# An adaLN block with a ternary FFN: output stores and elementwise work moved on ScalarE, rounding of W2 moved from GpSimd to VectorE

## The diff under test

The |W1| sums of ScalarE are divided otherwise among the halves of the gate stage; squares come after later column groups; the affine of tile 1 comes one pair earlier. ScalarE starts the first 16 output stores, between its signs of W2. VectorE rounds W2: eight items in the last four pairs of FFN1, eight between the quantisings of tile 1, sixteen after the first four output evictions. TensorE takes the sum of |W2| after pair 12, not 11. W1 is rounded by GpSimd as before.

```diff
-ABS_MID = {2: 2, 3: 3, 4: 2, 5: 3, 6: 4}
-ABS_END = {1: 3, 3: 5, 5: 4}
+ABS_MID = {2: 2, 4: 2, 6: 2}
+ABS_END = {1: 3, 3: 8, 4: 2, 5: 7}
...
@@ sync_program
         for i in range(23, 32):
-            if i in (23, 24, 25, 27, 28, 30):
-                store_out(stored)
-                stored += 1
             load_item(item_tern(1, i))
-        for n in range(stored, 16):
-            store_out(n)
...
@@ gpsimd_program
         for d in range(KC):
-            for i in range(4):
-                tern_round(1, 4 * d + i)
             if d >= 1:
                 store_w2q(d - 1)
...
@@ tensor_program
-            if p == 11:
+            if p == 12:
                 E.wait_ge(sBv, 3)
                 abs_sum(1)
...
@@ scalar_program
+        def store_out(n):
+            t, d = F2ORDER[n]
+            E.wait_ge(sO2, n + 1)
+            E.dma_start(out=out_img[d][:, t * NT:(t + 1) * NT],
+                        in_=OT[n % 2]).then_inc(sOD[n % 2], 16)
...
+            if p == 4:
+                h2_affine(5)
             for n in range(6 + 3 * p, min(9 + 3 * p, 32)):
                 tern_sign(0, n)
-            if p == 5:
-                h2_affine(5)
...
-        for n in range(16, 32):
+        for n in range(16, 24):
             tern_sign(1, n)
+        store_out(0)
+        store_out(1)
+        for n in range(24, 28):
+            tern_sign(1, n)
+        store_out(2)
+        store_out(3)
+        for n in range(28, 32):
+            tern_sign(1, n)
+        for n in range(4, 11):
+            store_out(n)
         scale_evac(4, BS1[0], B127X)
+        store_out(11)
...
@@ vector_program
-            when = (5, 6, 7, 9, 10, 11, 15, 15)
+            when = (5, 6, 7, 9, 10, 11, 13, 14)
...
+        def tern_round(i):
+            n = item_tern(1, i)
+            if i == 0:
+                E.wait_ge(sTm, 32)
+            ring_wait(E, n)
+            E.tensor_scalar(ring_slot(n), ring_slot(n), WSI[:, 1:2], MAGIC, ALU.mult,
+                            ALU.add).then_inc(sTm, 1)
...
             if p == 12:
                 w_scale(1)
+                E.wait_ge(sWsc, 2)
+            if p >= 12:
+                for i in range(2 * p - 24, 2 * p - 22):
+                    tern_round(i)
         ffn1_rest(1)
         combine(3, MX)
         scales(3, 1)
         for k in range(8):
             h_quant(1, 3, k)
+            tern_round(8 + k)
+        for j in range(40, 44):
+            mod_col(j)
         var(6)
-        for j in range(40, 48):
+        for j in range(44, 48):
             mod_col(j)
         gb_columns()
         for n in range(16):
             out_evac(n)
-            if n in (4, 5):
-                h2_norm(6, n - 4)
-            if n == 6:
+            if n < 4:
+                for i in range(16 + 4 * n, 20 + 4 * n):
+                    tern_round(i)
+            if n in (5, 6):
+                h2_norm(6, n - 5)
+            if n == 7:
                 h2_max(6)
                 combine(4, LMX)
```

More of the change, by code:

```diff
@@ L417, in sync_program @@
             load_item(n)
-        stored = 0
         for i in range(23, 32):
-            if i in (23, 24, 25, 27, 28, 30):
-                store_out(stored)
-                stored += 1
             load_item(item_tern(1, i))
-        for n in range(stored, 16):
-            store_out(n)
         for d in range(4):
@@ L456, in gpsimd_program @@
         E.dma_start(out=wide(xt(3), KC), in_=wide(xL[3], KC)).then_inc(sX[3], 16)
-        def tern_round(m, i):
-            n = item_tern(m, i)
+        def tern_round(i):
+            n = item_tern(0, i)
             ring_wait(E, n)
-            E.wait_ge(sWsc, m + 1)
-            E.tensor_scalar(ring_slot(n), ring_slot(n), WSI[:, m:m + 1], MAGIC,
+            E.wait_ge(sWsc, 1)
+            E.tensor_scalar(ring_slot(n), ring_slot(n), WSI[:, 0:1], MAGIC,
                             ALU.mult, ALU.add).then_inc(sTm, 1)
@@ L469, in gpsimd_program @@
         for i in range(32):
-            tern_round(0, i)
+            tern_round(i)
             if i == LEAD - 1:
@@ L816, in scalar_program @@
                     squares(1, 1, xt(1, 4, 4))
-                if t in (1, 2) and s == 0 and i in (0, 2):
-                    if i == 0:
+                if t in (1, 2) and s == 0 and i >= 2:
+                    if i == 2:
                         E.wait_ge(sX[t + 1], 16)
-                    squares(t + 1, i // 2, xt(t + 1, 2 * i, 4))
-                if h == 5 and i in (0, 2):
-                    if i == 0:
+                    squares(t + 1, i - 2, xt(t + 1, 4 * i - 8, 4))
+                if h == 5 and i >= 2:
+                    if i == 2:
                         E.wait_ge(sX2, 8)
-                    squares(4, i // 2, xt(0, 2 * i, 4))
+                    squares(4, i - 2, xt(0, 4 * i - 8, 4))
                 if i == 1 and h == 1:
@@ L880, in scalar_program @@
                 tern_sign(1, 2 * (p - 13) + 1)
-        for n in range(6, 16):
+        for n in range(6, 8):
             tern_sign(1, n)
         scale_evac(3, BS2[1], B127[:])
+        for n in range(8, 16):
+            tern_sign(1, n)
         E.wait_ge(sX2, 24)
@@ L896, in scalar_program @@
         squares(7, 1, xt(3, 4, 4))
+        store_out(12)
         mean(7)
         rstd(7)
+        for n in range(13, 16):
+            store_out(n)
         for p in range(NP):
```

## The computation

```python
mod = (silu(c) @ wmod).reshape(B, 6, 1, D)          # sa, ca, ga, sb, cb, gb
ga, gb = sign(ga)*max(|ga|, 0.25), sign(gb)*max(|gb|, 0.25)
h = layernorm(x) * (1 + ca) + sa
x = x + ga * minlstm(h, W_f, W_i, W_h)               # gates and a scan over time
h = layernorm(x) * (1 + cb) + sb
x = x + gb * bitlinear(gelu(bitlinear(h, W1, b1)), W2, b2)

def bitlinear(x, W, b):
    w_scale = clip(mean(|W|), 1e-5)                  # one number for the whole matrix
    Wq = clip(round(W / w_scale), -1, 1) * w_scale
    x_scale = clip(max(|x|, axis=-1), 1e-5)          # one number per token
    xq = clip(round(x * (127 / x_scale)), -128, 127) * (x_scale / 127)
    return xq @ Wq.T + b
```

## Where the time went without the edit

| what | value |
|---|---|
| median of 3 runs | 807.64 us (806.58 to 809.31) |
| profiled execution, its own time | 809.03 us |
| its span (slowest core) | 807.5 us |
| TensorE busy | 683.3 us (85%), 3004 matmuls |
| VectorE busy | 573.9 us (71%) |
| ScalarE busy | 398.7 us (49%) |
| GpSimd busy | 113.3 us (14%) |

### Its profile

The page is one execution under the profiler, slowest core; times in us unless marked ns, Lnnn a source line. Parts: engine busy times, 40 slices in busy tenths (PEclk is TensorE's granted clock), DMA queues, the critical chain, the costliest instruction groups (busy, mean ns, idle before and its releaser), DMA issues.

```text
span 807.5 us, 9552 instructions; the slowest of 8 cores (802.0 to 807.5 us)
## 1 busy us (share of the span) xinstructions
PE 683.3 (85%) x3004; PEld 298.4 (37%) x3004; DVE 573.9 (71%) x754; ACT 398.7 (49%) x525; POOL 113.3 (14%) x90
## 2 busy tenths in 40 slices
PE   1459798889879776688976989779999999899997
PEld 0124343334334332233432434334444444344443
DVE  1571989888988897879978773874786789682222
ACT  2207677997997886788747333231233433100000
POOL 1010000000004599000027023510000000000000
PEclk9699999999999989899988999989999999999999
DMA  8999898566242647278509658930200000113111
GB/s 183 253 260 168 267 305 257 188 237 205 80 156 105 235 153 237 105 242 261 200 1 293 202 174 207 232 118 27 79 1 0 1 1 1 65 40 118 66 39 40
DMA packets 33457, 117.11 MB, mean 145 GB/s; under 512 B 3840, under 2 KB 3968, under 8 KB 32896
## 3 DMA queue, kind: packets, MB, share of 16 engines
q1 hardware_dynamic: 30240, 101.73, 39.6%
q0 software_dynamic: 2880, 14.68, 9.1%
q10 hardware_dynamic: 288, 0.10, 0.1%
HBM read 114.40 MB, written 12.58 MB: 157 GB/s over the span
## 4 chain that ended last, share of the span: by engine, by line
PE 42%; DVE 22%; ACT 12%; issue 11%; DMA 8%; SPq 4%; POOL 1%; DVEq 1%; ACTq 0%; POOLq 0%
PE PS L605 17%; PE PS L585 15%; PE PS L534 6%; SPq L413 4%; DMA RG<-wmodC 3%; DMA out_img<-R 3%; DVE R L999 3%; DVE R L1079 2%; DMA RG<-w2T 2%; DVE R L1141 1%; ACT R L782 1%; ACT RG L743 1%; DVE RG L933 1%; DVE R L1097 1%; DVE R L989 1%
## 5 line engine op out<-in xcount | busy, mean ns | idle before, releaser
L585 PE MATMUL PS<-HS,W1Q 128*128 128x512 bf16 x1024 | 234.0, 391 | 16.2 <-DVE R L1128 6.4
L605 PE MATMUL PS<-R 128*128 128x512 bf16 x1024 | 229.3, 386 | 6.0 <-ACT R L764 2.5
L534 PE MATMUL PS<-HS,R 128*128 128x512 bf16 x704 | 162.2, 389 | 21.7 <-ACT R L721 11.8
L585 PEld LDWEIGHTS PS<-HS,W1Q 128*128 128x128 fp8e4 x1024 | 102.3, 101 | 146.9 <-issue 35.9
L605 PEld LDWEIGHTS PS<-R 128*128 128x128 fp8e4 x1024 | 101.1, 99 | 133.0 <-issue 18.2
L782 ACT ACTIVATE R<-R,CPF 128x512 bf16<-128x512 f32 x128 | 85.1, 713 | 96.3 <-DVE R L1128 96.2
L534 PEld LDWEIGHTS PS<-HS,R 128*128 128x128 bf16 x704 | 69.6, 99 | 112.5 <-issue 36.8
L462 POOL TENSOR_SCALAR RG<-RG,WSI 128x1024 f32<-128x1024 f32 x40 | 60.6, 1525 | 259.4 <-DVE WSI L1039 208.3
L1172 DVE SCALAR_TENSOR_TENSOR R<-PS,GBW,SX 128x512 f32<-128x512 f32 x32 | 23.9, 748 | 91.3 <-PE PS L605 73.7
L1128 DVE TENSOR_TENSOR R<-PS,SX 128x1024 f32<-128x1024 f32 x32 | 39.0, 1220 | 12.7 <-PE PS L585 12.7
L1141 DVE TENSOR_TENSOR R<-R 128x1024 bf16<-128x1024 bf16 x60 | 47.0, 783 | 0.8
(11 more groups left out here) (140 smaller groups left out, 666.1 us busy)
## 6 DMA issues: line engine op xcount, KB each, us to landing
RG<-w2T SPq DMA_DIRECT2D x49, 512.0 KB, 5.5
RG<-w1T SPq DMA_DIRECT2D x33, 512.0 KB, 6.9
RG<-wmodC SPq DMA_DIRECT2D x19, 512.0 KB, 10.8
W1Q<-wmodC SPq DMA_DIRECT2D x17, 512.0 KB, 11.2
R<-w1T SPq DMA_DIRECT2D x16, 512.0 KB, 5.2
out_img<-R SPq DMA_DIRECT2D x32, 256.0 KB, 3.0
W1Q<-w1T SPq DMA_DIRECT2D x15, 512.0 KB, 8.0
R<-wmx POOLq DMA_DIRECT2D x8, 768.0 KB, 22.0
```

The lines of the kernel that those rows point to most:

```text
L534: i = E.matmul(b[:, :], mw(e)[:, gi * 1024 + k * 128:gi * 1024 + (k + 1) * 128], ch(HS[t % 2], k), start=(k == 0), stop=(k == KC - 1))
L585: i = E.matmul(PS[bank + c][:, :], W1Q[:, hc * 1024 + k * 128:hc * 1024 + (k + 1) * 128], ch(HS[t % 2], k), start=(k == 0), stop=(k == KC ...
L605: i = E.matmul(ffn2_bank(n)[:, :], W2S[d % 4][:, kc * 128:(kc + 1) * 128], ch(H1[t % 2], kc), start=(kc == 0), stop=(kc == HC - 1))
```

## Expected

The prediction took no engine as full throughout, with TensorE standing still at hand-offs from VectorE. It summed 6 + 3 + 1.5 + 5 us saved against 11 added, about 5 us less: 803 us, range 793 to 812.

## Measured

Slower: a run takes 0.74% more time than it did.

| | kernel before | kernel after |
|---|---|---|
| median | 808.14 us | 813.6 us |
| ratio, 95% interval | 1 | 1.0074 (1.0056 to 1.0091) |
| profiled execution, its span | 807.5 us | 811.4 us |

The change makes the kernel 0.7% slower, some 6 us. In some executions one die of the chip runs at a lower clock and the time is longer; the ratios are of the others, so they differ a little from the quotients of the medians.

The account below looks back on a forecast made before the run.

Parts of the forecast that it names:

- items 8 to 15: Eight passes between VectorE's quantisings: 5 to 6 us added before the first output eviction, on which TensorE waits.
- The price of a pass: Each added VectorE pass of 1024 floats: 0.6 to 0.8 us, with 1.22 us as upper bound.
- The way named as the strongest to a slower kernel: Each pass costs 1.22 us, 19.5 us before the first output eviction against 14 us saved: about 813 us; slower had 0.23.
- The stores: Output stores given to ScalarE, off the W2 loads' queue: most of TensorE's 7.6 us wait goes, 6 us saved.
- sixteen of them behind the output evictions: Sixteen VectorE passes in FFN2, where TensorE has 6.9 us per group: they mostly hide.
- The sum of |W2| one pair later: Late in FFN1: asking for this sum one pair later saves some 3 of TensorE's 4.9 us wait.
- The moved |W1| sums and squares: Moved |W1| sums shorten TensorE's 11.8 us wait for softplus evictions by perhaps 1 or 2 us, 1.5 in the sum.
- VectorE's relief: At the turn from FFN1 to FFN2, GpSimd no longer rounds beside VectorE: some 5 us of VectorE time come back.
- the first eight roundings: Eight VectorE passes before the maximum of the second tile: 5 to 6 us, about paid by the 5 us of relief.

## Review

### Why the prediction was wrong

**The main cause.** Eight of the 32 roundings of W2, items 8 to 15, were put between VectorE's quantisings of tile 1. The prediction counted them at 5 to 6 us that delay only the first output eviction, on which TensorE waits. That was the failed step: for that first eviction TensorE waited 2.4 us before the change and not at all after it. Those items are also the weights of FFN2's third and fourth output blocks, and TensorE needs the first of them at its third group, while that eviction is due only at the seventh. VectorE reaches them only after the broadcast of tile 1's scale, which TensorE itself sends in the middle of the second group, and then does one every 2.6 us. TensorE stood 9.6 us before the third group, and that group took 9.45 us instead of 7.07 us. From FFN2's first group to the next statistics (of tile 2) the kernel took 44.9 us instead of 35.5 us (medians of the eight cores). With four of the eight rounded before the scale is made and one behind each of the first four quantisings, still on VectorE, this stretch took 35.1 us and the kernel 805.57 us, a ratio of 0.9963 to the kernel before where the change as made had 1.0074; with them on GpSimd it took 805.6 us, the same ratio. That is 1.1%, 8 to 9 us, and it turns the slower kernel into a faster one. A row of the profile tells a pass's price on its own engine; whom its result is due to, and when, must be read from the waits in the code.

**The price of a pass** was sized well. The estimate was 0.6 to 0.8 us under a bound of 1.22 us; 32 passes took 0.75 us each, and one followed another every 0.67 us. The Trainium skill, in "VectorE: DVE Perf Modes", section "Mode 2×_2P — use both read ports for one tensor", says that a float32 tensor_scalar runs at two results per cycle where an operation on two tensors does not; the 0.75 us against 1.22 us for 1024 floats agrees: the former is the faster, by 1.6 times. The way named as the strongest to a slower kernel, each pass at 1.22 us, gave a time of 813 us (it set 14 us of savings against the passes where the sum had 15.5) and met 813.6 us by luck, by another road: the passes were cheap and stood in the wrong place.

**The stores.** The prediction gave 6 us for moving the output stores off the queue of the loads, because TensorE waited 7.6 us for the maximum of tile 2. The wait was still 6.6 us. The first two stores now stood behind ScalarE's signs up to item 23; the first left at 498.3 us, while its block had been ready at 490.4 us, and the eviction that needs its buffer waited 10.3 us. Putting the stores ahead of those signs took this wait away and the time stayed at 813.44 us, since VectorE then waited 10.6 us for the W2 loads that its roundings need. With all roundings back on GpSimd and the rest of the change kept, the wait for that maximum was 4.0 us, the stretch between the statistics of tiles 2 and 3 took 76.0 us (80.4 us before, 78.3 us after; medians of the cores), and the kernel took 804.6 us, a ratio of 0.9939. So 4.4 us can be had in this stretch, and the change as made got 2.1 of them; how much is due to the stores is open, since no run moved them alone. The rest is what the roundings in VectorE's order took: in the four kernels with sixteen of them behind the output evictions, where the prediction let them mostly hide, the stretch took 78.3 to 78.7 us.

**The sum of |W2| one pair later** was sized well where it stands: TensorE's wait for it fell from 4.9 to 1.4 us. But FFN2's first weights can't be made before that sum is known, and the wait for them grew from 1.5 to 7.55 us. On the slowest cores of the two profiles TensorE arrived there 8.0 us after the scale of W2 was ready before the change and 4.5 us after it with the change, while that group's weights took 9.6 us and 12.0 us from the scale. So 3.5 of these 6 us are the gain at the sum paid back. The wait was 7.31 us with GpSimd rounding too, so VectorE's roundings did not make it. Why the weights came 2.4 us later was not tried; a candidate are the quantisings that were moved into the last pairs of FFN1: in the trace one of them stands between two VectorE evictions, now 5.3 us apart and 3.5 us before, and the third and fourth signs come behind the second of these. From FFN1's first matmul to FFN2's first group the kernel took 155.4 us where it took 157.6 us before (medians of the cores), so up to there 2.2 us were saved in all.

**The moved |W1| sums and squares** show no gain. The softplus waits fell by 1.7 us, as forecast, but the waits for squares grew by 5.7 us. FFN1 started 0.9 us earlier by the median of the cores, less than the cores differ among themselves (270 to 276 us), and in the four other kernels, which have the same gate stage, 1.0 to 1.6 us later than before the change.

**VectorE's relief** came: beside GpSimd its uint16 pass had taken 1.16 us, and in the last pairs of FFN1 after it took 0.42 us. It paid for the first eight roundings, as forecast: the combined maximum of tile 1 was done 162.2 us after FFN1's first matmul with the change, and 164.0 us after it with all roundings back on GpSimd (168.8 us before the change; medians of the cores). TensorE waited 4.3 us for that maximum before and not at all after, but this is no gain of the relief: it did not wait with GpSimd rounding either, since it stood at FFN2's first group in the meantime.

### What to carry to other kernels

Before work is moved into another engine's order, list the deadline of each result and put the work ahead of any wait that the engine must first sit out; here four cheap passes in a 3 us gap before a scale made TensorE wait at most 1.3 us for that scale, and the same passes behind it cost a stall of 9.6 us. A wait removed ahead of a data dependency comes back at the next point where that data is due (3.5 us less for the sum, 6.0 us more for the weights, 3.5 us of them because TensorE came earlier). When two transfers feed one engine's ordered work, moving one ahead may only change which of them is late.

### What was not expected of the hardware

- After a stand of 7.3 to 9.6 us TensorE's next 32 matmuls took 8.5 to 9.8 us in all these kernels, against 7.07 us without one: such a wait cost 1.4 to 2.7 us more than itself. Shorter stands, of 3.5 to 6.6 us, were followed by 8.75 to 9.8 us. The granted clock between 420 and 440 us was 0.74 in the kernel after and 0.98 before.
- GpSimd slowed down in turn: with all roundings there and VectorE busy in the last pairs of FFN1, its first five passes took 7.83 us together, against 6.30 us in the kernel before, and 1.12 us for one pass alone (slowest core of each profile); VectorE's uint16 pass beside it took 1.32 us against 0.42 us:

```profile
421.03 7.83 POOL L456 TENSOR_SCALAR RG<-RG,WSI 128x1024 f32<-128x1024 f32 x5 [89.80 <-DVE WSI L1055]
421.11 1.32 DVE L1113 TENSOR_SCALAR R<-R 128x1024 uint16<-128x1024 uint16 x1 [0.24 <-DVE WSI L1055]
```

- A 256 KB output store took up to 12.4 us to land when W2 loads were under way, and 3.2 us as a median (kernel after, 480 to 560 us), although its queue was another one. The Trainium skill, in "DMA: Bandwidth & Descriptors", section "Issuing engines are not separate DMA queues", says that transfers begun by different engines interleave on the same 16 DMA engines. The 10 us from issue (498.3 us) to the eviction that waited for it (508.4 us) agrees; in the last FFN2 stage, where no W2 items are loaded, 16 such stores took 2.4 us as a median and 2.8 us at most.
